# Graph attention layer: three quads of the first sum between the projections, and a last row tile summed in half a bank

### What does this kernel compute?

```python
Wh = jnp.einsum('bnd,od->bno', h, W)
s1 = Wh @ a1
s2 = Wh @ a2
e = jax.nn.leaky_relu(s1[:, :, None] + s2[:, None, :], negative_slope=0.2)
e = jnp.where(adj > 0, e, -9e15)
attention = jax.nn.softmax(e, axis=-1)
h_prime = jnp.einsum('bij,bjd->bid', attention, Wh)
x = _layernorm(x + h_prime, axis=-1)          # eps 1e-5
```

### What was edited?

The first batch of TensorE gets the sums of quads 0, 1 and 2 of the first row tile: quad 0 behind projection 10, quad 1 behind projection 13 (ahead of the edges of quad 3), quad 2 behind projection 15. The bank of that row tile also serves to spread the score rows, so score row 1 is spread behind projection 9, not 10, and ScalarE copies it out behind values 9, not 11. The first row tile's own step is left with quad 3.

The last row tile is summed in columns 0 to 255 alone, three passes of 256 columns for each source tile. No upper half is copied or added; VectorE takes the divisor and the residual from the bank, GpSimd no longer makes the negated mean and the bias, and VectorE, not ScalarE, normalises the row.

```diff
+            def aggregate_last(c, gpar, par):
+                for t in range(NT):
+                    rows = slice(c * P, (c + 1) * P)
+                    for half, part in ((HIGH, HI), (HIGH, LO), (LOW, HI)):
+                        mm = pe.matmul(acc[c % 2][:, 0:D], w_half[:, gpar, t, half, rows], v[:, par, t, part],
+                                       start=(t == 0 and half == HIGH and part == HI),
+                                       stop=(t == NT - 1 and half == LOW))
+                return mm
...
+            def first_sum(q):
+                pe.wait_ge(w_ok, q + 1)
+                pe.wait_ge(lo_ok, q * TQ + TQ)
+                aggregate(0, 0, 0, range(q * TQ, q * TQ + TQ))
...
                     project(n)
+                    if n == 13:
+                        first_sum(1)
                     if n in (3, 7, 9, 13):
                         first_edges((3, 7, 9, 13).index(n))
-                    if n in (5, 10):
-                        spread_row(n // 5 - 1)
+                    if n in (5, 9):
+                        spread_row((5, 9).index(n))
+                    if n == 10:
+                        pe.wait_ge(s1_in[1], 16)
+                        first_sum(0)
+                    if n == 15:
+                        first_sum(2)
...
-                    if s == 0:
-                        pe.wait_ge(s1_in[1], 16)
-                    for q in range(4):
+                    if s == STEPS - 1:
+                        aggregate_last(c, gpar, par).then_inc(acc_ps, 1)
+                        return
+                    for q in range(3 if s < SUMS else 0, 4):
...
-                    if n in (5, 11):
-                        X = (5, 11).index(n)
+                    if n in (5, 9):
+                        X = (5, 9).index(n)
                         act.wait_ge(row_ps, X + 1)
                         nc.scalar.activation(s1r[:, X], acc[0][:], ACT.Copy).then_inc(s1_in[X], 16)
...
-            upper_half(STEPS - 1)
             normalise(STEPS - 2)
             act.wait_ge(o_ok, STEPS - 1)
             store_rows(STEPS - R, 0, R - 1)
-            normalise(STEPS - 1)
+            act.wait_ge(last_norm, 1)
+            store_rows(STEPS - R, R - 1, R)
...
+            dve.wait_ge(acc_ps, STEPS + A0)
+            rd_ok = link(nc.vector.reciprocal(rd[:, i:i + 1], acc[i][:, D1:D]))
+            dve.wait_ge(dve_chain, rd_ok)
+            nc.vector.scalar_tensor_tensor(out=yb[:, slot, row, 0:D1], in0=acc[i][:, 0:D1], scalar=rd[:, i:i + 1],
+                                           in1=xr[:, slot, row, 0:D1], op0=ALU.mult, op1=ALU.add).then_inc(y_ok, 1)
...
+            dve.wait_ge(rs_ok, STEPS)
+            nc.vector.tensor_scalar(y, y, mv[:, 0:1], rs[:, i:i + 1], ALU.subtract, ALU.mult).then_inc(last_norm, 1)
             check(STEPS - 1)
```

More of the change, by code:

```diff
@@ L85, in gat_kernel @@
     QD = 8
+    SUMS = 1
     POOL_MASKS = (1, 3, 5)
@@ L195, in gat_kernel @@
         last_mv = sem("last_mv")
+        last_norm = sem("last_norm")
         sq_ok = sem("sq_ok")
@@ L474, in last_row @@
                 pool.wait_ge(o_ok, STEPS - 2)
-                nc.gpsimd.tensor_scalar(nmu[:, slot, row:row + 1], mv[:, 0:1], -1.0, 0.0,
-                                        ALU.mult, ALU.add).then_inc(mean_ok, 1)
                 pool.wait_ge(var_ok, STEPS)
[L478 to L482, removed]
+                nc.gpsimd.tensor_tensor(rs[:, i:i + 1], ve[:, slot, row:row + 1], consts[:, 1:2], ALU.pow).then_inc(rs_ok, 1)
             def first_masks(q, tiles):
@@ L749, in normalise @@
                     act.wait_ge(o_ok, r + 1)
[L750 to L753, removed]
+                    store_rows(r - 3, 0, R)
             def first_batch():
@@ L1024, in _ @@
             run(group)
[L1025 to L1028, removed]
+            slot, row, i = row_home(STEPS - 1)
+            y = yb[:, slot, row]
+            dve.wait_ge(acc_ps, STEPS + A0)
[3 more added lines that the diff above has]
+                                           in1=xr[:, slot, row, 0:D1], op0=ALU.mult, op1=ALU.add).then_inc(y_ok, 1)
             dve.wait_ge(y_ok, STEPS + U0)
             dve.wait_ge(last_ok, GROUPS)
-            nc.vector.bn_stats(st[:], yb[:, rows.slot, rows.c]).then_inc(last_st, 1)
+            nc.vector.bn_stats(st[:], y).then_inc(last_st, 1)
             dve.wait_ge(last_st, 1)
             nc.vector.bn_aggr(mv[:], st[:]).then_inc(last_mv, 1)
+            dve.wait_ge(rs_ok, STEPS)
+            nc.vector.tensor_scalar(y, y, mv[:, 0:1], rs[:, i:i + 1], ALU.subtract, ALU.mult).then_inc(last_norm, 1)
             check(STEPS - 1)
```

### What did one profiled run look like?

The page is one execution under the profiler, slowest core; times in us unless marked ns, Lnnn a source line. Parts: engine busy times, 40 slices in busy tenths (PEclk is TensorE's granted clock), DMA queues, the critical chain, the costliest instruction groups (busy, mean ns, idle before and its releaser), DMA issues.

```text
span 823.3 us, 16243 instructions
## 1 busy us (share of the span) xinstructions
PE 803.9 (98%) x5294; PEld 524.8 (64%) x5294; DVE 745.4 (91%) x1738; ACT 622.2 (76%) x1157; POOL 219.3 (27%) x753
## 2 busy tenths in 40 slices
PE   7799999999999999999999999999999999999996
PEld 5566666666666666666666666666666666666663
DVE  4978999999999999999999999999999999999972
ACT  5858887887887787787787788788788788777622
POOL 3912222222222222222222222222222222222222
PEclk9999999999999999999999999999999999999999
DMA  9999998888888878898787987778897786788301
GB/s 315 324 154 287 307 304 247 233 224 239 267 273 237 238 218 233 268 277 245 209 238 235 267 278 231 246 209 245 262 281 244 200 251 204 242 256 259 103 19 45
DMA packets 139334, 193.81 MB, mean 235 GB/s; under 512 B 20464, under 2 KB 69872, under 8 KB 139248
## 3 DMA queue, kind: packets, MB, share of 16 engines
q1 hardware_dynamic: 106496, 175.92, 71.9%
q10 hardware_dynamic: 32752, 16.84, 7.0%
HBM read 175.90 MB, written 16.84 MB: 234 GB/s over the span
## 4 chain that ended last, share of the span: by engine, by line
PE 90%; DVE 1%; issue 0%; ACT 0%; POOL 0%; POOLq 0%; DVEq 0%
PE acc L550 51%; PE acc L551 26%; PE ps_w L542 9%; PE ps_x L533 3%; PE ps_c L562 2%; DVE w L957 0%; DVE ps_e L944 0%; DVE z L883 0%; DVE mask L922 0%; ACT yb L746 0%; POOL rs L478 0%; DVE st L1031 0%; DVE ps_e L941 0%; DVE v L855 0%; ACT upper L726 0%
## 5 line engine op out<-in xcount | busy, mean ns | idle before, releaser
L550 PE MATMUL acc<-v,w 128*128 128x512 f16 x2048 | 671.7, 379 | 0.0
L551 PE MATMUL acc<-v,w 128*128 128x256 f16 x2048 | 558.1, 272 | 0.0
L550 PEld LDWEIGHTS acc<-v,w 128*128 128x128 f16 x2048 | 200.2, 98 | 229.2
L957 DVE SCALAR_TENSOR_TENSOR w<-s1r,words,ps_e 128x512 f32<-128x512 f32 x496 | 337.5, 744 | 4.8
L712 ACT ACTIVATE mask<-adj_q,consts 128x2048 uint8<-128x2048 int32 x124 | 321.2, 2591 | 11.3 <-DMA adj_q<-in_adj 11.1
L551 PEld LDWEIGHTS acc<-v,w 128*128 128x128 f16 x2048 | 200.2, 98 | 23.6
L726 ACT ACTIVATE upper<-acc 128x256 f32<-128x256 f32 x128 | 48.9, 382 | 115.9 <-PE acc L551 115.7
L459 POOL TENSOR_SCALAR ve<-ssq 128x1 f32<-128x1 f32 x127 | 24.2, 190 | 341.3 <-ACT sq L733 341.3
L542 PE MATMUL ps_w<-wt_hl,xT 128*128 128x258 f16 x738 | 102.7, 275 | 1.1 <-DVE xT L846 1.1
L883 DVE TENSOR_TENSOR z<-acc,upper 128x256 f32<-128x256 f32 x128 | 54.3, 424 | 49.9 <-ACT upper L726 46.5
L944 DVE TENSOR_SCALAR ps_e<-ps_c,bits 128x256 int32<-128x256 int32 x180 | 92.8, 546 | 0.0
(11 more groups left out here) (86 smaller groups left out, 476.7 us busy)
## 6 DMA issues: line engine op xcount, KB each, us to landing
adj_q<-in_adj SPq DMA_DIRECT2D x128, 1024.0 KB, 11.0
xr<-in_x SPq DMA_DIRECT2D x33, 512.0 KB, 14.0
xg<-in_x SPq DMA_DIRECT2D x31, 512.0 KB, 8.9
out_y<-yb ACTq DMA_DIRECT2D x31, 512.0 KB, 13.5
s1r<-s_rows SPq DMA_DIRECT2D x30, 256.0 KB, 8.5
s_rows<-words ACTq DMA_DIRECT2D x30, 2.0 KB, 10.0
out_y<-yb ACTq DMA_DIRECT2D x1, 384.0 KB, 2.5
w_sb<-in_L_gnn_W SPq DMA_DIRECT2D x1, 256.0 KB, 2.7
```

What stands on the lines that cost most here:

```text
L550: pe.matmul(acc[c % 2][:], w_half[:, gpar, t, HIGH, rows], vt, start=(t == 0), stop=False)
L551: mm = pe.matmul(acc[c % 2][:, 0:D], w_half[:, gpar, t, LOW, rows], vt[:, 0:D], start=False, stop=(t == NT - 1))
L957: last = nc.vector.scalar_tensor_tensor(out=w[:, slot, c * TQ + j], in0=s1r[:, slot], scalar=words[:, (first + c) * TQ + j, 1:2], in1=edge ...
```

### What were the times without the change?

| what | value |
|---|---|
| time, median of 3 runs | 826.76 us (825.99 to 827.32) |
| profiled execution, its time | 825.05 us |
| profiled execution, its span | 823.3 us |
| TensorE busy | 803.9 us (98%) |
| VectorE busy | 745.4 us (91%) |
| ScalarE busy | 622.2 us (76%) |
| GpSimd busy | 219.3 us (27%) |
| granted TensorE clock | 0.999 |
| ScalarE waiting for adjacency transfers, 37 to 140 us | 11.1 us in 5 waits |
| TensorE idle before the edges of quad 3 at 32.71 us | 1.41 us |
| VectorE's weights of quad 3 begin | 37.41 us |
| first row tile's sums on TensorE | 37.52 to 42.72 us |
| last row tile's final matmul begins | 815.72 us |

### Did it help?

The kernel needs nearly the same time, 0.36% less.

The changed kernel takes 823.6 us (median of 8 runs, 821.6 to 826.36), the kernel before 826.82 us beside it (8 runs, 825.99 to 828.78). The ratio is 0.9964 with a 95% interval of 0.995 to 0.9978, so it is about 3.0 us faster (1.8 to 4.1).

What follows compares the result with a forecast made beforehand. TensorE was taken as the limit over nearly all of the span, with the tail on the path to the end. About 1.5 us from the tail plus 0.2 from the first batch made 1.7: 825.0 us, range 823.2 to 826.4.

Steps and rivals of the forecast that it cites:

- the 0.2 us for the first batch: Gain counted for moving first-row-tile sums into TensorE's early gaps, after nearly all of 1.3 to 1.8 us is lost again.
- The first batch's sums: Quads 0 and 1 fill TensorE gaps, quad 3 waits for VectorE's weights; the first row tile ends 1.3 to 1.8 us sooner.
- the last step: At 75.54 us TensorE's 0.73 us wait, set by a late adjacency transfer, grows instead; only 0.2 us is kept.
- The tail: Behind and in the last row tile: 0.83 + 0.15 + 0.6 - 0.1, about 1.5 us saved.
- 0.83 for the upper half and the addition: From 816.02 us to the reciprocal at 816.90 us: of 0.88 us all but some 0.05 is saved.
- 0.15 for the negated mean: The mean's operation ahead of the power goes, saving 0.15 us.
- 0.6 for the bias and ScalarE's normalising: From nb to the store, 0.85 us plus 0.14 handover, one VectorE operation of about 0.25 us replaces them, saving 0.6.
- 0.1 in the sums: Last tile's sums: 48 passes of 256 columns replace 16 of 512 and 16 of 256; perhaps 0.1 us lost.
- The rival: Shifted ScalarE and TensorE order delays adjacency transfers by 3 us or more: about 828.5 us; chance of slower 0.06.

### Why was the prediction right in direction and range, and where it failed?

The change made the kernel 3.0 us faster (826.82 to 823.6 us). The prediction was 825.0 us, 1.8 us under the 826.76 us known then, so it had the direction, and its range of 823.2 to 826.4 held the time, near its lower end. It saw a little over half of the gain, because one term of its sum, the 0.2 us for the first batch, was too small.

**The main cause.** The gain has two independent parts of about the same size. With the first batch's part alone the kernel took 823.63 us against 825.15 us of the kernel before beside it, a ratio of 0.9981, 1.6 us; with the last row tile's part alone it took 823.27 us, a ratio of 0.9985, 1.2 us (0.3 to 2.1; the medians differ by 1.9). Together that is 2.8 of the 3.0 us.

**The first batch's sums: right until the last step.** The prediction said that quads 0 and 1 of the first sum fall into gaps of TensorE, that quad 3 must wait for VectorE's weights, and that the first row tile ends 1.3 to 1.8 us sooner. The trace shows it: from 24 to 41 us TensorE's idle time fell from 4.17 to 2.62 us, 1.55 less, and quad 3 waits 1.72 us for its weights. From TensorE's edges at 22 us, which are the same operation in all runs, to the end of that tile's sums it is 18.97 us with the first batch's part alone and 20.37 us with the tail's part alone, 1.40 us more; in the profiled execution of the changed kernel the sums end 1.14 us sooner (41.58 against 42.72 us). Then came the step that failed: "nearly all of that to be lost again", since TensorE later waited for VectorE, which waited for ScalarE, which waited for an adjacency transfer; 0.2 us was counted. The first batch's part alone gave 1.6 us. The chain of waits was real in the execution that was read: the transfer there held a mask of ScalarE until 63.05 us and TensorE waited 0.73 us at 75.54 us. But it was taken for a fixed bound, and it depends on when a transfer lands in one execution: where TensorE waited, its transpose came 12.49 us or more behind the beginning of that mask (63.05 to 75.54 us before, 61.39 to 73.88 in a second execution of the changed kernel), and the mask moves. With the first batch as before and only the tail changed, another profiled execution had the same mask begin at 60.58 us and TensorE didn't wait at 75 us at all. Against this execution that of the first batch's part alone, where TensorE doesn't wait there either, reaches that point 1.40 us sooner (50.89 against 52.29 us from the edges at 22 us). Nor did the transfer stay where it was when TensorE was earlier: counted from the same edges the mask began 0.9 us sooner after the change (39.85 against 40.73 us), 1.0 sooner with the first batch's part alone than with the tail's part alone (37.46 against 38.49), and 0.3 sooner with the whole change than with the score row alone (39.18 against 39.47). These are single executions, and what moved it isn't shown.

**What the transfers cost.** With eight of the early transfers cut to a quarter the old kernel took 824.14 us beside 825.15 (ratio 0.9989, 0.9 us, 0.2 to 1.7), and its profile has no wait at 75 us. The first batch's part on top gave 1.3 us, and 1.6 us with full transfers: no loss to the transfers can be measured. In single executions some of it goes: the profiled one of the changed kernel waits 1.39 us there and passes that point only 0.48 us sooner (75.06 against 75.54 us), so that its span is only 1.7 us shorter.

**The tail: right in sum.** Predicted 1.5 us, by terms of 0.83 for the upper half and the addition, 0.15 for the negated mean, 0.6 for the bias and ScalarE's normalising, less 0.1 in the sums. From the first operation behind the sums to the end of the span the trace went from 7.28 to 5.76 us, 1.5 us. The three passes of 256 columns cost next to nothing: 5.40 us from the first matmul of the last tile to the first operation behind it before, 5.44 after. VectorE's normalising took 0.41 us where 0.25 was put down, so from the start of GpSimd's power to the last store it is 818.66 - 817.63 = 1.03 us against 820.32 - 818.78 = 1.54 before, 0.51 saved and not 0.6; from GpSimd's operation on the variance to its power it is 0.34 against 0.42 us, 0.08 saved and not 0.15. The upper half's full 0.88 us and the nearly free passes make up for it, so the closeness of the sum is partly luck. Alone this part measured 1.2 us (0.3 to 2.1).

**The rival: fell.** The prediction's way to a slower kernel was that the shifted order delays the transfers by 3 us or more. In the two profiled executions of the changed kernel the mask made from the late transfer began at 62.02 and 61.39 us, against 63.05 us before.

**What stays open.** How the first batch's 1.6 us divides between the moved sums and the earlier score row. With the score row alone spread a tile sooner the kernel took 824.29 us beside 825.39, 1.3 us, with an interval of 0.3 to 2.3; in its trace the first tile's sums end 0.50 us sooner (19.87 against 20.37 us from the edges at 22 us), and the two gaps of 1.67 and 1.42 us that the sums fill are still there. So the trace gives the sums the larger share, 0.9 of 1.40 us, and the times can't tell.

### What carries over to other kernels?

An engine that is the limit nearly everywhere has its cheap time where it still idles: work of the busy stretch moved into those gaps pays by the idle time that really goes (1.55 us of 3.9 us moved here), not by the work moved. Before a later wait is taken as eating such a gain, ask whether it is fixed by the program or by when a transfer lands; one profiled execution can't tell, and a discount for it should be a share, not the whole. At the tail, count operations and handovers from the last matmul to the last store, and the gain can be read closely: 1.5 us was forecast here and 1.5 us read from the trace, though the times hold it only to 0.3 to 2.1 us.

The Trainium skill, Perfetto Trace Analysis, section "Optimization Strategy", says that a kernel whose most-contended engine changes over time may gain from interleaving those regimes; this case agrees, as TensorE was busy 12.19 of the 18 us from 20 to 38 us before, where GpSimd was the busiest with 16.32, and 36.81 of the 37 us from there to 75 us; interleaving gave 1.6 us.

### What did the runs show of the hardware?

The moment at which one and the same 1 MB transfer was ready for ScalarE ranged from 59.40 to 63.05 us over six profiled executions with full transfers, of five kernels, so that a wait of TensorE at 75 us was 0.73, 1.39 or 0.54 us in three of them and under 0.2 us or absent in the other three. The Trainium skill, DMA: Bandwidth & Descriptors, section "Issuing engines are not separate DMA queues", says that transfers started by different engines run on the same 16 DMA engines and interleave. The trace doesn't contradict it: a 2 KB score row stored by ScalarE took 12.9 us (median) to land in the kernel before between 30 and 80 us, while the 1 MB loads were under way. But it still took 9.9 and 12.0 us in the two kernels with eight of the loads cut to a quarter, so no run here shows how much the loads do to it, or what causes the spread.

The kernel before took 826.82 us in one set of runs, 825.15 us in a second and 825.39 us in a third, the second and third on different chips; the difference of 1.7 us is as large as each part of the change, so only kernels run side by side were compared.
